# Full-height self scores, and cross scores and cross values by groups of heads, in a decoder layer

**Trace summary.** How to read it: one execution, slowest core, us unless ns; L and a number is a source line. 1 busy time by engine, 2 the same in 40 slices (tenths; PEclk the granted TensorE clock), 3 DMA queues, 4 the chain that set the end, 5 groups by cost and what they waited for, 6 DMA issues and landing times. The chain is left out here.

```text
span 267.1 us, 4732 instructions; the slowest of 8 cores (263.2 to 267.1 us)
## 1 busy us (share of the span) xinstructions
PE 237.1 (89%) x1572; PEld 185.0 (69%) x1572; DVE 193.1 (72%) x390; ACT 152.6 (57%) x444; POOL 131.3 (49%) x211
## 2 busy tenths in 40 slices
PE   0977599999999999999999999999999999969273
PEld 0966477888887777667778777767766565958162
DVE  1649999547999763675664776554568787899976
ACT  3456447538876755766655586696668673644000
POOL 1047444245777542643544375465968555105321
PEclk9999977759999999999999999999999999999869
DMA  6993025898005685860000028000000000000002
GB/s 190 251 314 114 0 58 128 191 203 210 4 0 118 142 207 127 222 146 11 0 0 4 0 12 281 27 0 2 1 2 1 0 2 0 0 2 0 0 2 79
DMA packets 11495, 20.39 MB, mean 76 GB/s; under 512 B 2704, under 2 KB 7568, under 8 KB 11472
## 3 DMA queue, kind: packets, MB, share of 16 engines
q1 hardware_dynamic: 11472, 20.10, 29.8%
HBM read 10.39 MB, written 0.52 MB: 41 GB/s over the span
## 5 line engine op out<-in xcount | busy, mean ns | idle before, releaser
L1030 POOL TENSOR_SCALAR x_prob<-x_prob,x_rden 128x256 f32<-128x256 f32 x64 | 30.9, 495 | 26.2 <-DVE x_rden L1217 25.6
L411 POOL TENSOR_SCALAR s_prob<-s_prob,s_rden 128x128 f32<-128x128 f32 x32 | 18.1, 564 | 33.6 <-DVE s_rden L615 33.6
L403 POOL TENSOR_TENSOR s_rotated<-s_rotated,s_rot_b 128x512 f32<-128x512 f32 x16 | 22.8, 1425 | 19.5 <-DVE s_rotated L583 11.1
L606 DVE TENSOR_REDUCE s_nmax<-score 128x3 f32<-128x384 f32 x32 | 17.6, 550 | 12.0 <-PE score L749 11.9
L671 PE MATMUL pair<-s_xt_hi,s_wqk_hi 128*128 128x256 f32 x64 | 20.8, 325 | 5.0 <-ACT s_qk_biased L457 4.9
L1125 ACT ACTIVATE x_prob<-score,x_nmax 128x256 f32<-128x256 f32 x44 | 20.6, 480 | 5.9 <-DVE x_nmax L1212 5.7
L1351 PE MATMUL turned<-ident,x_prob 128*128 128x128 f32 x128 | 20.6, 285 | 0.7 <-ACT x_prob_t L1118 0.5
L746 PE MATMUL score<-s_k_high,s_q_stack 64*128 64x128 f32 (+1 forms) x56 | 20.4, 364 | 0.0
L672 PE MATMUL pair<-s_xt_lo,s_wqk_hi 128*128 128x256 f32 x64 | 19.3, 301 | 0.0
L673 PE MATMUL pair<-s_xt_hi,s_wqk_lo 128*128 128x256 f32 x64 | 19.2, 299 | 0.0
L583 DVE TENSOR_TENSOR s_rotated<-s_qk_biased,s_tables 128x512 f32<-128x512 f32 x16 | 18.8, 1173 | 0.0
(11 more groups left out here) (227 smaller groups left out, 744.1 us busy)
## 6 DMA issues: line engine op xcount, KB each, us to landing
s_k_cross<-s_halves SPq DMA_DIRECT2D x28, 128.0 KB, 2.4
s_q_stack<-s_halves SPq DMA_DIRECT2D x28, 128.0 KB, 2.4
f_w_in<-f_w SPq DMA_DIRECT2D x2, 1024.0 KB, 8.6
s_k_high<-s_halves SPq DMA_DIRECT2D x14, 128.0 KB, 2.4
raw_weights<-a_w_qk SPq DMA_DIRECT2D x2, 512.0 KB, 5.0
s_v_tok<-a_w_v SPq DMA_DIRECT2D x2, 512.0 KB, 12.1
raw_weights<-a_w_o SPq DMA_DIRECT2D x2, 512.0 KB, 11.6
s_tables<-rope SPq DMA_DIRECT2D x1, 768.0 KB, 13.3
```

Source lines behind the costliest of these rows:

```text
L403: nc.gpsimd.tensor_tensor(rotated[:, n % 3, :, :], rotated[:, n % 3, :, :], rot_b[:, n % 2, :, :], ALU.add).then_inc(rotated_done.sem, 1)
L411: nc.gpsimd.tensor_scalar(pr[:, 0:P], pr[:, 0:P], rden[:, h % 4, 0:1], 1.0, ALU.mult, ALU.mult)
L606: nc.vector.tensor_reduce(nmax3[:, t % 4, :], s_bank[t % 2][:, 0:TRI].rearrange("p (n k) -> p n k", k=P), axis=AX.X, op=ALU.max, negate=Tr ...
L1030: last = nc.gpsimd.tensor_scalar(pr, pr, rden[:, h % 4, q:q + 1], 1.0, ALU.mult, ALU.mult)
```

**Timings so far.**

- time, median of 3 runs: 272.78 us (269.38 to 273.09)
- profiled execution: its time, span of its slowest core: 269.22 us, 267.1 us
- spans of the 8 cores: 263.2 to 267.1 us
- PE busy: 237.1 us (89%)
- PE weight load: 185.0 us (69%)
- DVE busy: 193.1 us (72%)
- ACT busy: 152.6 us (57%)
- POOL busy: 131.3 us (49%)

**Reference program.**

```python
# x, ctx: [16, 256, 256]
def attn(x):                                   # 16 heads of 64
    proj = x @ W_in.T + b_in
    q, k, v = ...                              # [b, 16, 256, 64]
    q, k = rope(q), rope(k)
    att = einsum('bhqd,bhkd->bhqk', q, k) / sqrt(64)
    att = softmax(where(tril, att, -inf))
    return einsum('bhqk,bhkd->bhqd', att, v).reshape(b, t, 1024) @ W_out.T + b_out

def xattn(x, ctx):                             # 16 heads of 16
    Q, K, V = proj(x, Wq, bq), proj(ctx, Wk, bk), proj(ctx, Wv, bv)
    att = softmax(einsum('bhqd,bhkd->bhqk', Q, K) / sqrt(16))
    return einsum('bhqk,bhkd->bhqd', att, V).reshape(b, t, 256) @ Wo.T + bo

x = x + attn(layernorm(x))
x = x + xattn(layernorm(x), ctx)
x = x + ffn(layernorm(x))                      # bit_linear, depthwise conv, silu, bit_linear
```

**Modification.** Self scores: `k_high` (64 rows, two heads' groups in one tile) becomes `k_padded`, 128 rows of which GpSimd clears the lower 64 once at the start; the second matmul then takes all 128 rows, as the first does. Cross scores: two heads at a time at every other step, their matmuls interleaved, each head in its own 32 rows. Cross values: four heads at a time at every fourth step, each in its own 32 columns, with six slots for the transposed probabilities in place of four. The raw weights have no tile of their own any more: self-attention's are staged in `x1` and a small tile, and cross-attention's in its probability tiles, and these are loaded later, behind the moves of the first three groups of batch 1. The rotary table has one copy, without the scaled one, and ScalarE applies the scale when it adds the bias.

```diff
--- before.py
+++ after.py
...
@@ -164,7 +160,7 @@
     wv_lo = early("wv_lo", [P, KT, 1024], f32r)
-    tables = early("tables", [P, 2, 3, T])
+    tables = early("tables", [P, 3, T])
     bias_qk = early("bias_qk", [P, 16])
...
@@ -198,7 +195,7 @@
     k_cross = sb("k_cross", [P, NJ, GROUPS, T], f32r)
-    k_high = sb("k_high", [P, NJ // 2, GROUPS, T], f32r)
+    k_padded = sb("k_padded", [P, NJ, GROUPS, T], f32r)
     v_tok = sb("v_tok", [P, TT, H * HD])
@@ -214,7 +211,7 @@
     flat_prob, flat_prob_t, flat_v = (x[:, :, :].rearrange("p a b -> p (a b)") for x in (prob, prob_t, v_tok))
-    slot = [core.raw[:, 1024 * n:1024 * n + 1024] for n in range(2)]
+    slot = [x1[:, :, :, :].rearrange("p a b c -> p (a b c)"), stage[:, :]]
     staged = slot + [flat_prob[:, 0:1024], flat_prob_t[:, 0:1024], flat_v[:, 0:1024], flat_v[:, 1024:2048]] + slot
...
@@ -314,7 +312,7 @@
                 weights.load(sp, n)
-            sp.dma_start(tables[:, :, :, :], t["rope"]).then_inc(tables_loaded, 16)
+            sp.dma_start(tables[:, :, :], t["rope"][:, 1, :, :]).then_inc(tables_loaded, 16)
             weights.load(sp, 5)
@@ -332,29 +330,28 @@
         def move_k(j, ready=None):
 
-            odd, done = j % 2, k_moved[j].sem
+            done = k_moved[j].sem
             rows = slice(32 * j, 32 * j + 32)
             for part in range(2):
                 if ready:
                     sp.wait_ge(*ready[part])
-                k_at = 64 * (1 - (part ^ odd))
+                k_at = 64 * (1 - part)
                 for half in range(2):
                     o = 32 * half
                     sp.dma_start(k_cross[k_at + o:k_at + o + 32, j, :, :].bitcast(f32),
                                  halves[rows, 1, part, half, :, :].bitcast(f32)).then_inc(done, 16)
                     if part == 0:
-                        o += 64 * odd
-                        sp.dma_start(k_high[o:o + 32, j // 2, :, :].bitcast(f32),
+                        sp.dma_start(k_padded[o:o + 32, j, :, :].bitcast(f32),
                                      halves[rows, 1, 0, half, :, :].bitcast(f32)).then_inc(done, 16)
 
         def move_q(j, ready=None):
 
-            odd, done = j % 2, q_moved[j].sem
+            done = q_moved[j].sem
             rows = slice(32 * j, 32 * j + 32)
             for part in range(2):
                 if ready:
                     sp.wait_ge(*ready[part])
-                q_at = 64 * (part ^ odd)
+                q_at = 64 * part
                 for half in range(2):
                     o = 32 * half
@@ -414,6 +411,9 @@
         def start():
+            nc.gpsimd.memset(k_padded[64:P, :, :, :].bitcast(f32).rearrange("p a b c -> p (a b c)"),
+                             0.0).then_inc(k_cleared, 1)
+            pool.wait_ge(k_cleared, 1)
             reciprocal_deviation(0)
@@ -452,10 +452,12 @@
                 act.wait_ge(products_done.sem, products_done.after(b, n - 1))
+            is_key = group(n) >= 4
             for half in range(2):
                 col = 2 * group(n) + half
                 last = nc.scalar.activation(qk_biased[:, n % 2, half, :], pj[n % 2][:, T * half:T * half + T],
-                                            ACT.Identity, bias=bias_qk[:, col:col + 1])
+                                            ACT.Identity, bias=bias_qk[:, col:col + 1],
+                                            scale=1.0 if is_key else HD ** -0.5)
             last.then_inc(qk_biased_done.sem, 1)
@@ -524,12 +526,14 @@
             weights.split_hi(nc, act, 0)
+            act.wait_ge(bias_loaded, 16)
+            nc.scalar.mul(bias_qk[:, 0:8], bias_qk[:, 0:8], HD ** -0.5).then_inc(bias_scaled, 1)
             weights.split_hi(nc, act, 1)
             split_xt(0)
             weights.split_hi(nc, act, 2)
             weights.split_hi(nc, act, 3)
             weights.split_hi(nc, act, 4)
-            act.wait_ge(bias_loaded, 16)
+            act.wait_ge(bias_scaled, 1)
             for n in range(7 + HI_LAG):
@@ -575,13 +579,13 @@
                 dve.wait_ge(rotated_done.sem, rotated_done.after(b, n - 1))
-            t, s = u // 4, n % 2
-            nc.vector.tensor_tensor(rot_b[:, s, :, :], qk_biased[:, s, ::-1, :], tables[:, t, 1:3, :], ALU.mult)
+            s = n % 2
+            nc.vector.tensor_tensor(rot_b[:, s, :, :], qk_biased[:, s, ::-1, :], tables[:, 1:3, :], ALU.mult)
             if n >= 3:
 
                 dve.wait_ge(half_lo_done.sem, half_lo_done.after(b, n - 2))
             nc.vector.tensor_tensor(rotated[:, n % 3, :, :], qk_biased[:, s, :, :],
-                                    tables[:, t, 0:1, :].to_broadcast([P, 2, T]),
+                                    tables[:, 0:1, :].to_broadcast([P, 2, T]),
                                     ALU.mult).then_inc(products_done.sem, 1)
@@ -732,7 +736,8 @@
             out = s_bank[h % 2]
-            r = slice(64 * (j % 2), 64 * (j % 2) + 64)
+            if h == DIRECT * GROUPS and first:
+                pe.wait_ge(k_cleared, 1)
             for q, keys, at in ((0, P, 0), (1, 2 * P, P)):
@@ -743,7 +748,7 @@
                        start=True, stop=False)
-                    mm(out[:, at:at + keys], q_stack[r, j, g, tok], k_high[r, j // 2, g, 0:keys],
+                    mm(out[:, at:at + keys], q_stack[:, j, g, tok], k_padded[:, j, g, 0:keys],
                        start=False, stop=False)
...
@@ -861,6 +866,7 @@
     SLOT = 32
+    SLOTS_T = 6
     NG = 4
@@ -875,12 +881,15 @@
 
-    starts = [sum(columns[:n]) for n in range(3)] + [0]
+    prob = sb("prob", [P, 4, 2 * T])
+    prob_t = sb("prob_t", [P, SLOTS_T, 2 * T])
+    ctx_in = sb("ctx_in", [P, KT, T])
     wk, wq, wv, wo = halves = [[sb(f"w{n}_{half}", list(src.shape), f32r) for half in ("hi", "lo")]
                                for n, src in zip(names, sources)]
+    staged = [x[:, :, :].rearrange("p a b -> p (a b)")[:, at:at + 1024] for x in (prob, prob_t) for at in (0, 1024)]
     hi_done, lo_done = sem("weights_hi_done"), sem("weights_lo_done")
-    weights = Weights([(src, core.raw[:, at:at + size], hi[:, :, :], lo[:, :, :])
-                       for src, at, size, (hi, lo) in zip(sources, starts, columns, halves)],
+    weights = Weights([(src, raw[:, 0:size], hi[:, :, :], lo[:, :, :])
+                       for src, raw, size, (hi, lo) in zip(sources, staged, columns, halves)],
                       [sem(f"weights_loaded_{n}") for n in names], [(hi_done, n + 1) for n in range(4)],
...
@@ -949,7 +955,7 @@
     pt_odd_done = count("pt_odd_done", 8)
-    pv_done = count("pv_done", 16)
+    pv_done = count("pv_done", 4)
     y_hi_done = count("y_hi_done", 4)
@@ -973,6 +979,9 @@
 
+    def t_slot(b, h):
+        return (16 * b + h) % SLOTS_T
+
     def s_bank(b, h):
@@ -993,23 +1002,19 @@
         def load_weights():
-            for done in before.weights_lo_done:
-                sp.wait_ge(*done)
-            for n in range(3):
+            sp.wait_ge(before.qk_ready.sem, before.qk_ready.after(B, 0))
+            weights.load(sp, 0)
+            load_ctx(0)
+            for n in range(1, 4):
                 weights.load(sp, n)
-
-        def load_first_ctx():
-            wait_for_weights_memory(sp)
-            load_ctx(0)
 
         def load():
             for dst, src in ((signs[:, :], t["signs"]), (bias_q[:, :], t["c_b_q"]), (bias_k[:, :], t["c_b_k"]),
                              (bias_v[:, :], t["c_b_v"]), (bias_o[:, :], t["c_b_o"])):
                 sp.dma_start(dst, src).then_inc(consts_loaded, 16)
-            weights.load(sp, 3, 0)
             load_ctx(1)
 
-        return load_weights, load_first_ctx, load
+        return load_weights, load
 
@@ -1093,6 +1098,7 @@
                 act.wait_ge(consts_loaded, 80)
+                wait_for_moves(act)
 
...
@@ -1129,7 +1135,7 @@
                 g = h // 4
-                act.wait_ge(pv_done.sem, pv_done.after(b, 4 * g + 4))
+                act.wait_ge(pv_done.sem, pv_done.after(b, g + 1))
                 if b * 4 + g >= 4:
...
@@ -1315,26 +1321,28 @@
             last.then_inc(v_ready.sem, 1)
 
-        def scores(b, h, first):
-
-            g, r = h // 4, slice(SLOT * (h % 4), SLOT * (h % 4) + SLOT)
+        def scores_of_two(b, h, first):
+
             if h % 8 == 0:
                 pe.wait_ge(q_lo_done.sem, q_lo_done.after(b, 1 + h // 8))
                 pe.wait_ge(k_mix_done.sem, k_mix_done.after(b, 1 + h // 8))
-            if h >= 3 or not first:
-                pe.wait_ge(exp_done.sem, exp_done.after(b, h - 2))
-            elif h < 2:
-
-                pe.wait_ge(before.exp_done.sem, before.exp_done.after(B, h - 1))
+            if h >= 2 or not first:
+                pe.wait_ge(exp_done.sem, exp_done.after(b, h - 1))
             else:
 
+                pe.wait_ge(before.exp_done.sem, before.exp_done.after(B, -1))
                 pe.wait_ge(before.v_done.sem, before.v_done.after(B, 0))
+            if h == 2 and first:
+                pe.wait_ge(before.exp_done.sem, before.exp_done.after(B, 0))
```

(83 more changed lines are left out.)

**After the run.** New time over old: 0.9536, so faster.

| | before | after |
|---|---|---|
| time, median | 271.5 us (269.38 to 273.09, 4 runs) | 257.5 us (255.29 to 259.38, 4 runs) |
| ratio to before | | 0.9536, interval 0.9488 to 0.9584 |
| profiled execution: its time, span of its slowest core | 269.22 us, 267.1 us | 259.38 us, 257.4 us |
| median span of the 8 cores there | 264.4 us | 254.8 us |

A forecast was written before the change was run, and what follows sets the result against it. The prediction took TensorE to bound the kernel from 58 to 226 us, with VectorE close from 58 to 93 us. Its terms, 4 + 8 + 5 + 3 - 4 = 16 us off 272.8, gave 256.8 us, range 247 to 267.

The forecast's parts named there:

- TensorE bounds the kernel from 58 to 226 us, so what it saves reaches the end: Whole kernel: TensorE is busy nearly throughout 58 to 226 us, so its savings should mostly reach the end; 16 us forecast.
- A self head falls from 1.12 to about 0.55 us of TensorE: Self scores: six full-height matmuls take about 0.55 us, saving 0.57 us a head, 16 us of TensorE for 28 heads.
- Of that 4 us reach the time in batch 0 and 8 in batch 1: Self-attention: of 7 us saved in batch 0 VectorE leaves about 4; of 9 us in batch 1, 8 count.
- Pairing the scores and grouping the values is worth 5 + 3 us: Cross-attention: scores gain 3 us from fewer entries and exits plus 2 of up to 8 by overlap; values 3 of 8.
- A pair waits for a later exponential and bunches work, 2 us: Cross scores: a pair waits for the latest step but one's exponentials and bunches VectorE and ScalarE work, costing 2 us.
- The late weight loads stall ScalarE for 2 us: Cross weights: loaded behind batch 1 moves, landing some 4 us after issue; ScalarE's splits can stall its exponentials, costing 2 us.

**Why the prediction was right in the total, and where its terms were wrong.**

The forecast was 256.8 us, 16 us off the 272.8 known then, in a range of 247 to 267; measured were 257.5 us, a ratio of 0.9536, which is 12.6 us. The main cause of the gain is the time that the change takes off TensorE in cross-attention, which TensorE bounded before. With only the steps of cross-attention put back the kernel took 267.2 us, and its stretch of batch 0 returned from 32.4 to the 39.2 us of before. TensorE was busy for 38.9 of those 39.2 us before, for 38.8 with the steps put back, and for 29.5 of 32.4 us in the changed kernel. The rest, full-height self scores and the late loads together, leaves 3 us (ratio 0.9895, interval 0.9822 to 0.9969): the full height is worth 6 us, and the loads cost at least 3.5.

- TensorE bounds the kernel from 58 to 226 us, so what it saves reaches the end: this held to a part. TensorE's busy time fell from 237.1 to 206.0 us, the time by 12.6 us. PE was busy in nearly all of each stretch before; after, other limits stand close behind. From 58 to 92 us VectorE is the limit:

```profile
58.00:92.00 34.00, 30.95 (x249) 26.30 (x247) 33.01 (x64) 25.56 (x85) 25.78 (x30) 1.00 0.41 92
```

  The third busy number is VectorE's, 33.01 of 34 us.

- A self head falls from 1.12 to about 0.55 us of TensorE: measured 0.61, so 14.3 us for 28 heads, against 16 forecast. The mechanism is right: a matmul of 64 rows between matmuls of 128 rows costs at both its borders (0.15 us from the matmul ahead of it and 0.26 us to the one behind), and one of 128 rows, half of them zeros, costs less (0.06 and 0.11 us).

- Of that 4 us reach the time in batch 0 and 8 in batch 1: mis-sized. The stretches gained 2.5 us in batch 0, and 2.0 and 2.6 us in batch 1, beside the stretch with the stall. Putting the 64-row matmul back alone cost 6 us (263.3 us), half of the 12.

- Pairing the scores and grouping the values is worth 5 + 3 us: mis-sized, too low. Both overlaps were complete, which the forecast took for possible and counted at 2 of 8 us for the scores and 3 of 8 for the values. Two heads' scores take 0.67 us where one head's took 0.66, and four heads' values 1.00 us where two heads' took 0.98. TensorE saves 18 us there, and with the steps put back the time is 9.7 us longer. With the scores alone put back it was 264.9 us. Batch 0 of cross-attention took 35.4 us then, 3.0 us more than with pairs, and 3.8 us less than with the values put back too. A part of the 264.9 is TensorE's clock: in batch 1 seven cores were at the lower level for 6.8 to 13.7 us and took 36.2 to 37.6 us, and the eighth, at the upper level, took 34.7, no more than with pairs.

- A pair waits for a later exponential and bunches work, 2 us: the waits are there, 7.7 us of TensorE for cross exponentials on the slowest core, in an engine that has 2.9 us of slack in batch 0. What they cost the time was not measured by itself.

- The late weight loads stall ScalarE for 2 us: the mechanism is right, the size was not. ScalarE waited 8.3 us, because the faster self heads brought it to its split at 101.4 us, while the load was issued at 102.9 us and landed at 109.6. The forecast took the 105.7 us of the slower kernel for the time of the split, and some 4 us for the landing, which took 6.7. The stretch from head 4 to head 8 of batch 1 grew from 10.8 to 17.1 us. With the splits moved three heads later the kernel took 254.0 us, 3.5 us less. With the key weights alone loaded earlier it took 258.4 us: the wait went on to the next weight.

- TensorE's clock was not in the forecast. With the idle time in the stall, TensorE fell to 1.2 GHz on all 8 cores, for 6.8 to 13.6 us of the time from 100 to 125 us, where the kernel before had 2.4 GHz on seven of eight. How much of the 17.1 us that is was not measured apart from the stall. With half-height scores and no long stall the slowest core kept the upper level there.

So two errors of about equal size met: self-attention and its stall together were put at 12 - 2 us and gave 3, and cross-attention was put at 8 - 2 us and gave 9.7. Most mechanisms were named, but that the total came out within 1 us of the median was luck.

**What to carry to other kernels.**

Count a matmul of another height or width by the distance to its neighbours' starts and not by its rows: padding it to its neighbours' height with zeros can be cheaper, and small ones belong together in different row or column groups. When the busiest engine is relieved, look up when each load is issued against the time at which the now faster engines will ask for it, since an engine that works in its own order and waits for one late load holds all that stands behind it. A saving on the bounding engine counts in full only until another engine's work, or a chain of waits, is as long in that stretch. And look up the clock before a longer stretch is put down to the edit: a group of matmuls that took longer in one place may have run at the lower level.

**What the runs showed of the hardware.**

- The matmuls of two heads, in different row groups and different score banks, overlapped in either order of issue: with the four matmuls of one head ahead of the four of the other, the second head's first still started 0.02 us after the first head's, and the pair took 0.68 us, as with the two interleaved. The Trainium skill, TensorE: Matmul & The Clock Gate, section Part 3: Packing small matmuls — row/col tiling, says that matmuls keep their program order in start and end. These records differ: the second in the order of the kernel's text, at 182.85 us, begins 0.2 us after the fifth, at 182.64 us. Here the measurement decides, for matmuls in different row groups.
- Four column groups overlapped in either order of issue too: sixteen instructions took 1.00 us with the four groups in turn and 1.01 us with two groups and then the other two. Eight instructions in two groups took 0.98 us. At the lower level of the clock the sixteen took 1.87 us.
- The lower level of the clock costs time where TensorE has no slack. With the 6.4 us without scores, up to 112.0 us, the granted clock was 0.66 from 110 to 120 us on the slowest core. In self-attention of batch 0, where TensorE was busy throughout, cores of the kernel before with about 2 us or less at the lower level took 40.0 to 40.1 us and cores with 7.7 us or more took 42.7 to 42.8 us. Where TensorE has slack no cost is seen: in batch 1 of cross-attention, to head 15, cores of the changed kernel with 3.4 us at the lower level took 34.8 to 34.9 us and cores with 6.8 us took 34.4 to 35.7 us.
